# Attention block: three x slots, another order of loads, and half of the feature turn moved from TensorE to a transposing DMA

**Trace summary.** One profiled execution on the slowest core, in us unless ns is written; L12 is line 12 of the kernel. 1 busy time (PEld: TensorE's weight loads), 2 busy tenths in 40 slices (PEclk: granted clock), 3 DMA queues, 4 the chain that ended last, 5 costly groups with the idle time before them and its releaser, 6 DMA issues.

```text
span 1713.7 us, 34803 instructions; the slowest of 8 cores (1703.5 to 1713.7 us)
## 1 busy us (share of the span) xinstructions
PE 1650.0 (96%) x11712; PEld 923.8 (54%) x11712; DVE 689.7 (40%) x1836; ACT 892.4 (52%) x1333; POOL 87.0 (5%) x193
## 2 busy tenths in 40 slices
PE   2788999999999999999999999999999999999998
PEld 2645574555555555555555555555555555555555
DVE  3657437243442424243533333334524242424242
ACT  2333202564555656554556565645556565656566
POOL 1000000000000000000000000000000000000000
PEclk8999999999999999999999999999999999999999
DMA  9675241224122222222122222232222222222201
GB/s 151 106 128 104 46 82 27 50 51 88 39 54 60 54 60 54 60 54 60 39 58 57 60 54 60 54 73 54 51 63 54 60 55 60 54 60 54 60 29 47
DMA packets 62922, 106.60 MB, mean 62 GB/s; under 512 B 38688, under 2 KB 38688, under 8 KB 55456
## 3 DMA queue, kind: packets, MB, share of 16 engines
q0 software_dynamic: 8784, 62.13, 20.9%
q1 hardware_dynamic: 53968, 42.24, 8.7%
HBM read 141.32 MB, written 16.78 MB: 92 GB/s over the span
## 4 chain that ended last, share of the span: by engine, by line
PE 89%; DMA 5%; DVE 4%; issue 1%; DVEq 1%; ACT 0%; ACTq 0%; POOLq 0%
PE pb L620 30%; PE pb L616 27%; PE pb L632 13%; PE pb L648 13%; DMA ar<-xb 5%; PE pb L559 2%; PE pb L595 2%; DVE ar L309 2%; PE pb L550 1%; DVE ar L317 1%; DVEq L310 0%; DVE ar L418 0%; DVE part L421 0%; DVE ar L311 0%; ACT xnt L495 0%
## 5 line engine op out<-in xcount | busy, mean ns | idle before, releaser
L507 ACT ACTIVATE ar<-pb,cneg 128x512 bf16<-128x512 f32 x1024 | 701.4, 687 | 585.5 <-PE pb L648 579.0
L620 PE MATMUL pb<-xnt,ar 128*128 128x512 bf16 x2560 | 636.8, 379 | 0.0
L616 PE MATMUL pb<-xnt,ar 128*128 128x512 bf16 x2048 | 527.3, 379 | 0.0
L632 PEld LDWEIGHTS pb<-vt,ar 128*128 128x128 bf16 x4096 | 301.0, 98 | 202.4 <-issue 1.5
L648 PE MATMUL pb<-ar 128*128 128x512 bf16 x1024 | 388.0, 379 | 0.5 <-ACT ar L507 0.5
L620 PEld LDWEIGHTS pb<-xnt,ar 128*128 128x128 bf16 x2560 | 249.9, 98 | 248.4
L632 PE MATMUL pb<-vt,ar 128*128 128x129 bf16 x4096 | 378.5, 220 | 0.4 <-ACT ar L507 0.4
L616 PEld LDWEIGHTS pb<-xnt,ar 128*128 128x128 bf16 x2048 | 200.3, 98 | 191.8
L559 PE MATMUL pb<-ar,xnt 128*128 128x512 bf16 (+1 forms) x800 | 117.6, 310 | 7.6 <-ACT xnt L495 5.9
L418 DVE STREAM_TRANSPOSE ar<-ar 128x512 bf16<-128x512 bf16 x80 | 56.9, 711 | 156.8 <-ACT ar L529 156.2
L371 DVE RECIPROCAL rz<-pb 128x2 f32<-128x2 f32 x128 | 15.1, 160 | 255.8 <-PE pb L632 255.8
(11 more groups left out here) (68 smaller groups left out, 673.9 us busy)
## 6 DMA issues: line engine op xcount, KB each, us to landing
ar<-wblk POOLq DMA_DIRECT2D x36, 1056.0 KB, 8.7
ar<-xb POOLq DMA_DIRECT2D x16, 1024.0 KB, 10.0
ar<-xr SPq DMA_DIRECT2D x64, 256.0 KB, 2.7
out<-ar SPq DMA_DIRECT2D x64, 256.0 KB, 2.1
ar<-wvp POOLq DMA_DIRECT2D x4, 1024.0 KB, 22.3
ar<-law POOLq DMA_DIRECT2D x1, 1088.0 KB, 16.6
ar<-ar SPq DMA_TRANSPOSE x64, 2.7
ar<-cosf POOLq DMA_DIRECT2D x1, 512.0 KB, 15.4
```

What stands on the lines that cost most here:

```text
L507: e.activation(exps[n % 4], bank[n % 3][:], AF.Exp, bias=cneg[:, u % 8:u % 8 + 1], scale=RSC).then_inc(s_exp, 1)
L616: mm = e.matmul(ps[:], wt[:, 128 * j:128 * j + 128], xn4[:, b, j, :] if j < 32 else hwT[:, 512 * b:512 * b + 512], start=j == 0, stop=j == 32)
L620: mm = e.matmul(ps[:], wt[:, 128 * j:128 * j + 128], xn4[:, b, j, :], start=j == 0, stop=j == 31)
L632: mm = e.matmul(bank[3 + k // 2][:, 256 * (k % 2):256 * (k % 2) + 129], exps[m % 4][:, 128 * k:128 * k + 128], vt4[:, i, u // 16, 0:129], ...
```

**Timings so far.**

| what | before |
|---|---|
| median of 3 runs | 1716.72 us (1715.71 to 1725.62) |
| profiled execution: its own time, its span | 1715.66 us, 1713.7 us |
| TensorE busy (matmul), share of the span | 1650.0 us, 96% |
| chain that ended last: TensorE; DMA; VectorE | 89%; 5%; 4% |
| first instruction of the L595 products | 209.4 us |
| normalising (L317) of tile 0, 4 and 15 ends at | 21.6, 76.3 and 193.7 us |
| in the steady stretch: statistics of a tile begin to normalising ends | 156.93 to 164.59 us |
| DMA share, 140 to 190 us (five windows of 10 us) | 0.71, 0.53, 0.69, 0.57, 0.45 |
| load of x, 1 MB landed: median to landing | 10.0 us |
| load of a weight block, 1056 KB landed: median to landing | 8.7 us |
| 800 to 1000 us, queue of SyncE: bytes, time of its packets as a share of 16 engines | 5.77 MB (9 stores and 9 loads of 256 KB, 8 transposes of 128 KB), 10.2% |
| 800 to 1000 us, queue of GpSimd: bytes, share | 5.41 MB written, 15.4% |

**Task.**

```python
def reference(x, wq, bq, wk, bk, wv, bv, W_base, b_base, W_router, b_router, lora_A, lora_B):
    xn = layernorm(x)                        # x: 4 x 2048 x 4096
    q, k = rope(xn @ wq + bq), rope(xn @ wk + bk)   # 32 heads of 128, 8 key heads
    v = xn @ wv + bv
    s = softmax(q @ k.T / sqrt(128)) @ v
    h, w = lora_A @ xn, sparsemax(W_router @ xn)    # 8 experts of rank 16
    g = silu(W_base @ xn + b_base + lora_B @ (h * w))
    return x + s * g
```

**Change tried.** There are three x slots instead of two; x is loaded ahead of the value weights at the start; tile t's load waits for tile t-3. From tile 4 on TensorE turns only features 0 to 2047 (two banks, alternating with the parity of the tile), and SyncE's queue turns features 2048 to 4095 with one transposing DMA for each tile, 128x2048 in bf16, each after the landing of the one before. VectorE normalises a tile in two halves, the upper one first. The load of `law` comes after the last turn, since its place is now used by the slots, and the values of tile 3 are made in four parts of 128 columns.

```diff
+def turned_banks(t):
+    return 4 * (t + 1) if t < 4 else 16 + 2 * (t - 3)
...
-        xs = [b16(32768, 4096), b16(40960, 4096)]
+        xs = [b16(32768, 4096), b16(40960, 4096), b16(51712, 4096)]
-        law3 = b16(51712, 4352).rearrange("p (fc c) -> p fc c", c=136)
+        law3 = b16(32768, 4352).rearrange("p (fc c) -> p fc c", c=136)
...
+            x_load(1)
             wv_load(0)
-            x_load(1)
+            x_load(2)
             wv_load(1)
-            for t in range(2, NT):
-                e.wait_ge(s_tr, 4 * (t - 1))
+            for t in range(3, NT):
+                e.wait_ge(s_tr, turned_banks(t - 3))
+                if t - 3 >= 4:
+                    e.wait_ge(s_xt, 16 * (t - 6))
                 x_load(t)
-                if t < 4:
-                    wv_load(t)
-                if t == 8:
-                    e.dma_start(out=law3..., in_=law).then_inc(s_law, 16)
+                if t < 5:
+                    wv_load(t - 1)
+            e.wait_ge(s_tr, turned_banks(NT - 1))
+            e.wait_ge(s_xt, 16 * (NT - 4))
+            e.dma_start(out=law3..., in_=law).then_inc(s_law, 16)
...
+            for t in range(4, NT):                     # SyncE
+                e.wait_ge(s_xnb, t + 1)
+                if t > 4:
+                    e.wait_ge(s_xt, 16 * (t - 4))
+                e.dma_start_transpose(out=xn4[:, t // 4, 16:32, 128 * (t % 4):128 * (t % 4) + 128],
+                                      in_=xs[t % 3][:, 2048:]).then_inc(s_xt, 16)
+            e.wait_ge(s_xt, 16 * (NT - 4))
...
-                e.tensor_scalar(x, x, rsd, nmr, ALU.mult, ALU.add).then_inc(s_xn, 1)
+                e.tensor_scalar(x[:, 2048:], x[:, 2048:], rsd, nmr, ALU.mult, ALU.add).then_inc(s_xnb, 1)
+                e.tensor_scalar(x[:, :2048], x[:, :2048], rsd, nmr, ALU.mult, ALU.add).then_inc(s_xn, 1)
                 if t == 4:
                     vadd(0)
+                if t == 5:
                     vadd(1)
-                if t >= 4:
+                    vadd(2)
+                if t >= 5:
                     vadd(t - 2)
...
-                for i in range(4):                     # ScalarE's copies, TensorE's turns
+                for i in range(4 if t < 4 else 2):
...
             def value(t, k, n):
-                e.wait_ge(s_tev, 4 * t + 4)
+                e.wait_ge(s_tev, turned_banks(t))
+                if t >= 4:
+                    e.wait_ge(s_xt, 16 * (t - 3))
...
             value(0, 1, 1)
+            turn(2)
             value(1, 1, 1)
-            turn(2)
...
             value(1, 2, 1)
+            turn(3)
             value(2, 2, 1)
-            turn(3)
+            value(3, 0, 1)
+            value(3, 1, 1)
+            value(3, 2, 1)
             value(0, 3, 1)
+            turn(4)
             value(1, 3, 1)
             value(2, 3, 1)
-            value(3, 0, 4)
+            value(3, 3, 1)
             for t in range(4, NT):
-                if t == 4:
-                    turn(4)
                 if t + 1 < NT:
                     turn(t + 1)
                 value(t, 0, 4)
```

More of the change, by code:

```diff
@@ L186, in build_nc @@
         sdv, rsd, nmr = f32(60616, 1), f32(60620, 1), f32(60624, 1)
-        htok = b16(36864, 2048)
-        zl, rv, mf = f32(40960, 128), f32(41472, 128), f32(41984, 128)
-        tau, sr, cnt, rc = f32(42496, 16), f32(42560, 16), f32(42624, 16), f32(42688, 16)
+        htok = b16(59904, 2048)
+        zl, rv, mf = f32(41984, 128), f32(42496, 128), f32(43008, 128)
+        tau, sr, cnt, rc = f32(43520, 16), f32(43584, 16), f32(43648, 16), f32(43712, 16)
         z3, rv3, mf3 = (a.rearrange("p (t c) -> p t c", c=8) for a in (zl, rv, mf))
@@ L195, in build_nc @@
         s_cst, s_id, s_m32, s_law, s_cs = sem("s_cst"), sem("s_id"), sem("s_m32"), sem("s_law"), sem("s_cs")
-        s_x = [sem("s_x0"), sem("s_x1")]
+        s_x = [sem("s_x0"), sem("s_x1"), sem("s_x2")]
         s_wv = [sem(f"s_wv{i}") for i in range(4)]
@@ L200, in build_nc @@
         s_out = [sem("s_out0"), sem("s_out1")]
-        s_yt = sem("s_yt")
+        s_yt, s_xt = sem("s_yt"), sem("s_xt")
         s_tr, s_v, s_lg, s_fill, s_s, s_av = sem("s_tr"), sem("s_v"), sem("s_lg"), sem("s_fill"), sem("s_s"), sem("s_av")
@@ L209, in build_nc @@
         s_sd, s_tev, s_exp, s_sq, s_t, s_hwT = sem("s_sd"), sem("s_tev"), sem("s_exp"), sem("s_sq"), sem("s_t"), sem("s_hwT")
-        s_ini, s_var, s_xn, s_vadd, s_lev, s_hw = sem("s_ini"), sem("s_var"), sem("s_xn"), sem("s_vadd"), sem("s_lev"), sem("s_hw")
+        s_ini, s_var, s_xn, s_xnb, s_vadd, s_lev, s_hw = sem("s_ini"), sem("s_var"), sem("s_xn"), sem("s_xnb"), sem("s_vadd"), sem("s_lev"), sem("s_hw")
         s_rope, s_nmax, s_bq, s_y, s_avf, s_res = sem("s_rope"), sem("s_nmax"), sem("s_bq"), sem("s_y"), sem("s_avf"), sem("s_res")
@@ L220, in x_load @@
             def x_load(t):
-                e.dma_start(out=xs[t % 2], in_=xb[128 * t:128 * t + 128, :]).then_inc(s_x[t % 2], 16)
+                e.dma_start(out=xs[t % 3], in_=xb[128 * t:128 * t + 128, :]).then_inc(s_x[t % 3], 16)
             def wv_load(k):
@@ L229, in _ @@
             e.dma_start(out=c_m32[:], in_=m32).then_inc(s_m32, 16)
+            x_load(1)
             wv_load(0)
-            x_load(1)
+            x_load(2)
             wv_load(1)
-            for t in range(2, NT):
-                e.wait_ge(s_tr, 4 * (t - 1))
+            for t in range(3, NT):
+                e.wait_ge(s_tr, turned_banks(t - 3))
+                if t - 3 >= 4:
+                    e.wait_ge(s_xt, 16 * (t - 6))
                 x_load(t)
-                if t < 4:
-                    wv_load(t)
-                if t == 8:
-                    e.dma_start(out=law3.rearrange("p fc c -> p (fc c)"), in_=law).then_inc(s_law, 16)
+                if t < 5:
+                    wv_load(t - 1)
+            e.wait_ge(s_tr, turned_banks(NT - 1))
+            e.wait_ge(s_xt, 16 * (NT - 4))
+            e.dma_start(out=law3.rearrange("p fc c -> p (fc c)"), in_=law).then_inc(s_law, 16)
             e.wait_ge(s_v, NT)
@@ L305, in _ @@
             for t in range(NT):
-                x = xs[t % 2]
-                e.wait_ge(s_x[t % 2], 16 * (t // 2 + 1))
+                x = xs[t % 3]
+                e.wait_ge(s_x[t % 3], 16 * (t // 3 + 1))
                 for i in range(8):
@@ L492, in _ @@
                 tb, c0 = t // 4, 128 * (t % 4)
-                for i in range(4):
-                    e.wait_ge(s_tr, t * 4 + i + 1)
+                for i in range(4 if t < 4 else 2):
+                    e.wait_ge(s_tr, (turned_banks(t - 1) if t else 0) + i + 1)
                     e.copy(xn4[:, tb, 8 * i:8 * i + 8, c0:c0 + 128],
-                           bank[i][:].bitcast(BF16).rearrange("p (fc c) -> p fc c", c=128)).then_inc(s_tev, 1)
+                           bank[i + (2 * (t % 2) if t >= 4 else 0)][:].bitcast(BF16).rearrange("p (fc c) -> p fc c", c=128)).then_inc(s_tev, 1)
             for st in range(LAST):
@@ L543, in turn @@
                 e.wait_ge(s_xn, t + 1)
-                for i in range(4):
-                    if t >= 1:
+                e.wait_ge(s_xnb, t + 1)
+                for i in range(4 if t < 4 else 2):
+                    if t >= 4:
+                        e.wait_ge(s_tev, turned_banks(max(t - 2, 3)))
+                    elif t >= 1:
                         e.wait_ge(s_tev, 4 * (t - 1) + i + 1)
-                    pt = bank[i][:].bitcast(BF16)
+                    pt = bank[i + (2 * (t % 2) if t >= 4 else 0)][:].bitcast(BF16)
                     for j in range(8):
                         fc = 8 * i + j
-                        mm = e.transpose(pt[:, 128 * j:128 * j + 128], xs[t % 2][:, 128 * fc:128 * fc + 128], c_id[:])
+                        mm = e.transpose(pt[:, 128 * j:128 * j + 128], xs[t % 3][:, 128 * fc:128 * fc + 128], c_id[:])
                     mm.then_inc(s_tr, 1)
             def value(t, k, n):
-                e.wait_ge(s_tev, 4 * t + 4)
+                e.wait_ge(s_tev, turned_banks(t))
+                if t >= 4:
+                    e.wait_ge(s_xt, 16 * (t - 3))
                 e.wait_ge(s_wv[k + n - 1], 16)
@@ L592, in _ @@
                 else:
-                    e.wait_ge(s_tev, 4 * NT)
+                    e.wait_ge(s_tev, turned_banks(NT - 1))
                 for fc in range(32):
```

**After the run.** Change in run time: +6.0%.

The change made the kernel slower: 1822.01 us (1819.21 to 1827.17) against 1717.46 us (1715.71 to 1725.62), a ratio of 1.0602 with a 95% interval of 1.0561 to 1.0644. The profiled execution took 1819.21 us, its span is 1817.7 us.

The account below looks back on a forecast made before the run. DMA engines, filled 9.1 us a tile, were to bound the first 209 us: 12 us at the start, 4 to 10 us over 11 tiles, some 3 us at the tail, less 2 us for `law`, gave 1697 us, range 1682 to 1722.

Parts of the forecast that it names:

- 12 us saved at the start: First 209 us: third slot and earlier x loads have tile 4 normalised near 64 us instead of 76 us.
- a smaller turn on TensorE: First 209 us: about 1 us of turn a tile leaves TensorE, which then needs some 8.1 us.
- DMA engines that would be filled for 9.1 us a tile: First 209 us: x about 5.6 us plus new transpose about 3.5 us make the engines the limit, against 9.5 us.
- The way to slower that it named: From 64 us: twelve transposes of 18 us in series end the stage near 287 us, 1794 us; slower by over 1%: 0.14.
- The third slot and the order of loads: Loads of x in the first 209 us: most of VectorE's waits for x, 54.1 us in all, are taken away.
- 3 us at the tail: Tail of the first 209 us: some 3 us less waiting.
- The late load of `law`: End of the first stage: `law` lands (8.7 us) behind the last value product (7.07 us), a cost of 2 us.

**Why the prediction was wrong.**

It forecast 1697 us, from 12 us saved at the start, a smaller turn on TensorE, and DMA engines that would be filled for 9.1 us a tile, a little under the 9.5 us of before. Measured were 1822.01 us.

- **The main cause of the outcome.** The transposing DMA and the load of x hold each other up when they are in flight together, and in the changed kernel the landing of one transpose releases both the next transpose and the next load. On the odd cores a transpose then lands in 22 to 23 us at the median and a tile takes 23 us, against 9.5 us before; that moves the end of the stage on the slowest core from 209.4 to 312.6 us, 103 us, and the kernel from 1717.46 to 1822.01 us. With a wait that lets a transpose start only when no load is in flight the kernel took 1740.33 us, each transpose landing in 4.2 to 5.3 us; with the loads of nine tiles left out it took 1692.93 us (one run); with no transposing DMA 1698.56 us.
- **The step that failed.** The prediction added the engines' time for a load (5.6 us) and for a transpose (3.5 us) to 9.1 us a tile, as if both used the engines as well together as alone. The two terms were about right: with no transpose beside them five loads held the 16 engines for 58.6% of 50 us, 5.9 us each, and with no load beside them eight transposes held them for 32.7% of 70 us, 2.9 us each. The sum was not: in flight together, eight of each held them for 59.4% and 27.0% of 182 us, 13.5 us and 6.1 us each, and each pair took some 23 us to land; the engines were held for 87% of the time and moved 69 GB/s, against 106 GB/s in the steady stretch before. A few packets make most of the difference: on core 5, 12% of the load's took 4 to 14.5 us, while the median stayed at 0.62 us. Even one after the other the two are better off, at 13.5 us a tile.
- **The way to slower that it named** was near to this one: transposes in series, each held up beside a load, at four times the longest landing of the small ones, 18 us a tile and 1794 us, with a chance of 0.14. The chain was right, and 23 us a tile was its true size; that the load is held up as well (10.0 us before, 23.0 us after) was not in it. That four times the longest landing came out near is in part luck: with nothing beside it four times the size takes 4.3 us against 2.7 us. The small transposes that the kernel already had gave the warning: they landed in 2.4 to 4.5 us, the same 128 KB nearly twice as late at times, and the new DMA is four times as large and released together with a load of 1 MB each time.
- **The start**: on the slowest core tile 4 was normalised at 68.9 us instead of 76.3 us, 7 us of the 12 us forecast.
- **The third slot and the order of loads** do help, somewhat more than forecast for them (12 us at the start and 3 us at the tail, less 2 us): without the transposing DMA the products behind the stage begin at 191 us on the slowest core, 18 us earlier, and TensorE sets the pace at 8.9 us a tile. What the smaller turn could have added is seen where the loads are left out: VectorE holds a tile at 8.4 us, so half a microsecond a tile, some 5 us in all (products at 187 us on the slowest core).
- **The late load of `law`**, for which 2 us were set aside, cost 0.7 and 0.8 us on two cores with the loads of nine tiles left out, where the pace was fastest; on the other cores TensorE did not wait for it.

On transposing DMAs the Trainium skill, page "Advanced Engine Details and Errata", section "X-Bar Transpose (TRN2)", says they are as fast as regular ones. The trace does not agree, even with no load beside them: with the loads left out, 4.20 MB in 22.9 us of engine time is 183 GB/s. In the kernel before, from 800 to 1000 us, SyncE's queue moved 5.77 MB in 20.4 us; less eight transposes of 128 KB, an estimate of 5.7 us at 183 GB/s, its plain copies moved 4.72 MB in 14.7 us, 321 GB/s. (The loads of x before wrote 5.24 MB in 29.3 us, 179 GB/s, but they read twice as many bytes as they write.)

The page "DMA: Bandwidth & Descriptors" of the Trainium skill, section "SWDGE vs HWDGE vs iDMA", says that each engine takes its queues in turn and switches only between packets. No run here shows the switching itself, and if the trace's packets are what is meant, turns alone do not explain the outcome: the packets last 18 ns and 0.62 us at the median, and the pair would need an estimated 5.9 + 2.9 = 8.8 us, not 23 us.

What stays open is what holds the few long packets, and why the odd cores took 22 us nearly every time and the even ones 11 us most of the time for the same pair. It is not the core alone, since three even cores had single landings of 23.5 to 25.1 us. On even core 6, with transposes of 11.3 us, 6% of the load's packets took over 2 us and none over 5.9 us. It isn't the even cores' loads and transposes of this stage: the last even core reached the products behind it at 234 us, and core 5 still needed 23 us a tile up to 289 us. The gap was gone in each of the four variants (transposes apart from the loads, none, no loads beside them, half the size).

**What to carry to other kernels.**

Don't price a transfer by its engine time alone when another will be in flight beside it; look at which semaphore releases both, since a shared release makes them collide at every step. When a transfer moves off a compute engine, ask first what that engine's work is worth there: here 1 us of turn a tile was given to engines already busy for 6 of 9.5 us, and VectorE stood half a microsecond behind TensorE. The parts of such a change should be timed apart: buffers and order alone made this kernel 1.0% faster.

**What the runs showed of the hardware.**

- A transpose of 128x2048 bf16 from SBUF to SBUF lands in 4.3 us alone, and beside a casting load of 1 MB in 11 to 12 us on even and 22 to 23 us on odd cores at the median, with single landings of 23.5 to 25.1 us on three even cores; at half the size in 3.0 us alone, and in 7 to 9 us at the median with loads about. The load, 10.0 us at the median before, then took 23.0 us to land on the slowest core.
- What grows is not the usual packet but a few: on core 5, 12% of the load's packets of 8 KB took 4 to 14.5 us beside transposes (none over 2.6 us before, in a stretch of 50 us), at an unchanged median of 0.62 us.
- Odd and even cores with the same program and amount of work differed by 79 to 85 us (medians of the odd and of the even ones) in each of four executions of the changed kernel; where the two kinds of transfer were kept apart, all cores lay within 12 us in each of four executions.
- TensorE's clock fell in short idle times: where it waited 10 to 14 us for each tile the granted clock went down to 1.2 GHz (0.50 in the rows), and the products behind the wait took 8.6 to 9.8 us instead of 7.07 us.
